# First attention layer: probabilities from stacked products and log rows in place of normalised transposes

## The edit

In the first layer the probabilities are no longer normalised and transposed. For each group of four heads the sums of the exponentials are turned into the negative logarithm (a guess from the bits of the number, then two Newton steps, each with an exponential on ScalarE and two small operations on GpSimd), the negative maximum is added, the result is split into a high and a low row and transposed by VectorE, and four DMAs put the two rows under a stack. The stack holds, per head, three blocks of 32 rows of queries (high, high again, low); the matching key stack holds key high, key low, key high and two rows of ones. One product of 98 rows per head, 77x512, then gives the transposed logarithm of the probabilities in `t_ps`, and the copy to `pT` becomes an exponential. The query stack is filled per group by twelve DMAs from tile to tile, eight issued by GpSimd and four by ScalarE. The transposed unit comes five slots after the slot of its number (before four), the values product of the first layer seven (before six). The first layer's keys carry the scale, the waits for the context stage's stores move to the front of the attention stage, and in the last slots some parts of the tail projection move.

```diff
+    T_LAG = (5, 4)
+    PV_LAG = (7, 8)
+    STACK = 3 * D + 2
-                pe.wait_ge(prob_done, 10 * m + 2 * g + 2)
-                        mm = nc.tensor.transpose(t_ps[0:WIN, hh, t * P:(t + 1) * P], e[:, g, at:at + WIN], ident[:])
+            def log_probs(m, mp, i, layer):
+                g, hp = divmod(i, 2)
+                ring = (mp * G + g) % 2
+                if hp == 0:
+                    pe.wait_ge(qs_in[ring], 2 * stack_count(m, mp, g))
+                    pe.wait_ge(qs_again[ring], stack_count(m, mp, g))
+                    pe.wait_ge(lse_in, 16 * (P // BLK) * (G * m + g + 1))
...
+                for hh in range(2):
+                    h = 2 * hp + hh
+                    mm = nc.tensor.matmul(t_ps[0:L, hh, :], k_st[0:STACK, g, h * L:(h + 1) * L], q_st[0:STACK, ring, h, :],
+                                          start=True, stop=True)
+                mm.then_inc(t_ready, 1)
+        def negative_lse(pool, m, par, g, layer):
...
+            for step in range(2):
+                pool.wait_ge(log_exp, 3 * q + 2 + step)
+                tt(log_e, log_e, den[:, b], ALU.mult).then_inc(lse_step, 1)
+                pool.wait_ge(lse_step, 6 * q + 2 * step + 1)
+                tt(log_n, log_n, log_e, ALU.subtract).then_inc(lse_step, 1)
...
+            tt(hi, by_head(row_max[:, b]), by_head(log_n), ALU.add).then_inc(lse_step, 1)
+            tt(log_e, row_max[:, b], log_n, ALU.add).then_inc(lse_step, 1)
+            pool.wait_ge(lse_step, 6 * q + 6)
+            tt(lo, by_head(log_e), hi.bitcast(F32), ALU.subtract).then_inc(lse_done, 1)
+        def stack_queries(queue, m, par, g, copies, landed):
+            ring = (par * G + g) % 2
+            for r, hl in copies:
+                for h in range(HG):
+                    queue.dma_start(q_st[r * D:(r + 1) * D, ring, h].bitcast(F32),
+                                    q_hl[h * D:(h + 1) * D, hl, g].bitcast(F32)).then_inc(landed[ring], 16)
+        def stack_from_pool(pool, m, par, g, layer):
+            pool.wait_ge(q_lo, G * m + g + 1)
+            if not (isinstance(m, int) and m == 0 and g < 2):
+                pool.wait_ge(t_ready, 10 * m + 2 * g - 2)
+            if not first(m, g):
+                pool.wait_ge(gate_done, G * m + g)
+            nc.gpsimd.tensor_tensor(gate, gate, gate, ALU.mult).then_inc(gate_done, 1)
+            stack_queries(pool, m, par, g, ((0, 0), (1, 1)), qs_in)
 # GpSimd, in each slot
-                    if u := s_unit(*a):
+                    if u := lse_unit(*a, lag=3):
+                        negative_lse(pool, *u)
+                    if u := stack_unit(*a):
+                        stack_from_pool(pool, *u)
+                    if (u := s_unit(*a)) and u[3] == 1:
                         normalise(pool, *u)
 # ScalarE
+                    if u := lse_unit(*a, lag=3):
+                        log_guess(m, mp, g)
...
-                        nc.scalar.activation(buf[0:WIN, 2 * hp:2 * hp + 2, :], t_ps[0:WIN], ACT.Copy).then_inc(t_copied, 1)
+                        rows, what = ((L, ACT.Exp), (WIN, ACT.Copy))[layer]
+                        nc.scalar.activation(buf[0:rows, 2 * hp:2 * hp + 2, :], t_ps[0:rows], what,
+                                             bias=log_c[0:rows, 1:2] if layer == 0 else 0.0).then_inc(t_copied, 1)
+                    if u := lse_unit(*a, lag=3):
+                        log_step(u[0], u[2])
...
+                        stack_queries(nc.scalar, m, mp, g, ((2, 0),), qs_again)
 # VectorE
+                    if u := lse_unit(*a, lag=3):
+                        transpose_lse(*u)
                     if su and su[3] == 0:
                         key_sums(*su)
-                        key_sums_inverse(*su)
 # SyncE, before the input loads of the slot
+                    if u := lse_unit(n, par, cur, prev, slot, lag=3):
+                        place_lse(sp, *u)
```

More of the change, by code:

```diff
@@ L19 @@
+import math
 from contextlib import ExitStack
+from dataclasses import dataclass
 import concourse.bass as bass
@@ L45 @@
 EPS = 1e-12
+LOG_UNIT = math.log(2.0) / 2 ** 23
+LOG_BIAS = math.log(2.0) * (127 - 0.043)
 WIN = 96
@@ L55 @@
 PASSES = ((0, 0), (0, 1), (1, 0))
+K_RING = 3
+@dataclass
+class ContextStores:
+    k_out: list
+    v_out: list
+    g_out: object
+    w1_out: list
+    k_units: int = 0
+    v_units: int = 0
 def program(nc, xT, ctxT, mask, L0_WqT, L0_WkT, L0_WvT, L0_WoT, L0_bo, L1_Wq, L1_Wk, L1_Wv, L1_Wkip, L1_Wvip,
@@ L620, in attention_block @@
         pipT = sb("pipT", [P, HT, BLK])
-        e = sb("e", [P, G, E_ROW])
+        e0 = sb("e0", [P, E_ROW])
+        with ExitStack() as early:
+            q_st = early.enter_context(nc.sbuf_tensor("a_q_st", [P, 2, HG, S], F32R))
+            k_st = early.enter_context(nc.sbuf_tensor("a_k_st", [P, G, GL], F32R))
+        e14 = sb("e14", [P, G - 1, E_ROW])
+        prod = sb("prod", [P, HT, L])
+        e = [e0[:]] + [e14[:, g] for g in range(G - 1)]
         pT = [sb(f"pT{i}", [P, HG, S]) for i in range(2)]
@@ L690, in s_unit, with t_units, lse_unit, stack_unit @@
             return of(*a, lag=1, count=2 * G)
-        def t_unit(*a):
-            return of(*a, lag=4, count=2 * G)
+        def t_units(*a):
+            return [u for layer in range(2) if (u := of(*a, lag=T_LAG[layer], count=2 * G, layers=(layer,)))]
+        def lse_unit(*a, lag):
+            return of(*a, lag=lag, count=G, stride=2, layers=(0,))
+        def stack_unit(*a):
+            return of(*a, lag=2, count=G, stride=2, layers=(0,))
         def pv_unit(*a):
@@ L772, in load_keys, with load_key_stack, place_lse, stack_count @@
                              keys[layer][g, rows, :, m - B * layer]).then_inc(key_in[g], 16)
+        def load_key_stack(sp, m, part):
+            g0, g1 = KS_PARTS[part]
+            for r, hl in enumerate((0, 0, 1)):
+                src = keys[0].rearrange("g (h d) e b l -> d (g h) e b l", d=D)[:, HG * g0:HG * g1, hl, m]
+                dst = k_st[r * D:(r + 1) * D, g0:g1].rearrange("p g (h l) -> p (g h) l", l=L)
+                sp.dma_start(dst.bitcast(F32), src).then_inc(ks_in[part], 16)
+        def place_lse(sp, m, par, g, layer):
+            sp.wait_ge(lseT_done, G * m + g + 1)
+            rows = q_st[3 * D:STACK, (par * G + g) % 2].rearrange("p h (t q r) -> p (h t) q r", t=NT, r=BLK)
+            for q in range(P // BLK):
+                sp.dma_start(rows[:, :, q, :].bitcast(F32), pipT[q * BLK:q * BLK + 2]).then_inc(lse_in, 16)
+        def stack_count(m, par, g):
+            return 8 * HG * G * (m - par) + 16 * HG * ((par * G + g) // 2 + 1)
         def load_gram(sp, r, par):
@@ L801, in pair_view, with softmax_cols @@
             g, tp = divmod(i, 2)
[L802 removed]
+            return e_v[g if layer == 1 else 0][:, 2 * tp:2 * tp + 2, :, 0:keys_of(layer)]
+        def softmax_cols(tile, m, par, i, layer):
+            g, tp = divmod(i, 2)
+            if layer == 1:
+                return tile[:, 0, 0:2 * HG]
+            return tile[:, (par * G + g) % 2, tp * 2 * HG:(tp + 1) * 2 * HG]
         def split_x_lo(pool, n, k, par):
@@ L835, in attention_block, with wait_context_stores @@
         block = ctx.enter_context(nc.Block())
+        def wait_context_stores(queue):
+            for r in range(K_RING):
+                queue.wait_ge(stores.k_out[r], 16 * len(range(r, stores.k_units, K_RING)))
+            for e in range(2):
+                for r in range(2):
+                    queue.wait_ge(stores.v_out[e][r], 16 * len(range(2 * r + e, stores.v_units, 4)))
+            queue.wait_ge(stores.g_out, 16)
+            for i in range(2):
+                queue.wait_ge(stores.w1_out[i], 16)
         @block.sync
         def _(sp):
+            wait_context_stores(sp)
             for g in range(G):
@@ L842, in _ @@
                 load_keys(sp, 0, g, 0)
+            for part in range(len(KS_PARTS)):
+                load_key_stack(sp, 0, part)
             sp.wait_ge(zeroed, 2)
@@ L865, in half @@
                         place_ip(sp, *ip)
+                    if cur == 0 and has_prev and slot in (1, 5):
+                        part = slot // 5
+                        sp.wait_ge(t_ready, 10 * n - 4 * (1 - part))
+                        load_key_stack(sp, n, part)
                     if slot == 4 and cur == 1 and nxt == 1:
@@ L958, in half @@
                         evac_o(*u)
-                    if u := t_unit(*a):
+                    for u in t_units(*a):
                         m, mp, i, layer = u
@@ L989, in exponentials @@
                                      ACT.Copy).then_inc(att_done, 1)
-                act.wait_ge(rden_done, 10 * m + i)
+                if not first(m - B, i):
+                    act.wait_ge(rden_done, 10 * (m - B) + i)
+                if isinstance(m, int) and m == B and tp == 0 and g in (1, 2):
+                    act.wait_ge(t_ready, 10 * B - (2, 0)[g - 1])
                 for b in range(2):
@@ L1041, in key_sums, with transpose_lse @@
                 dve.wait_ge(exp_done, c)
```

(31 more changed lines are left out.)

144 lines of the change are left out of this document (98 added, 46 removed).

## What the kernel has to compute

```python
def layer0(x, ctx):                      # per head: q (512,32), k and v (77,32)
    q, k, v = x @ Wq.T, ctx @ Wk.T, ctx @ Wv.T
    probs = softmax(q @ k.T / sqrt(32))
    return (probs @ v) @ Wo.T + bo + x

def layer1(x, ctx, mask):                # ctx split into text (73) and ip (4)
    probs_t = softmax(q @ k_text.T / sqrt(32))
    sem = l2norm(probs_t @ ctx_text) @ l2norm(ctx_ip).T
    probs_ip = softmax(q @ k_ip.T / sqrt(32) + 0.5 * sem) * mask
    return (probs_t @ v_text + probs_ip @ v_ip) @ W_out + b_out + x
```

## Where the time went without the edit

| | |
|---|---|
| time, median of 3 runs | 1275.45 us (1275.0 to 1275.99) |
| the profiled execution's own time | 1271.33 us |
| its span in the profile | 1269.5 us |
| PE busy | 1235.3 us (97%) |
| DVE busy | 744.0 us (59%) |
| ACT busy | 630.4 us (50%) |
| POOL busy | 445.9 us (35%) |
| granted TensorE clock, mean | 0.996 |
| DMA moved | 123.08 MB |

### Its profile

How to read it: one execution, slowest core, us unless ns; L and a number is a source line. 1 busy time by engine, 2 the same in 40 slices (tenths; PEclk the granted TensorE clock), 3 DMA queues, 4 the chain that set the end, 5 groups by cost and what they waited for, 6 DMA issues and landing times.

```text
span 1269.5 us, 23614 instructions
## 1 busy us (share of the span) xinstructions
PE 1235.3 (97%) x7742; PEld 1029.4 (81%) x7742; DVE 744.0 (59%) x1363; ACT 630.4 (50%) x2013; POOL 445.9 (35%) x391
## 2 busy tenths in 40 slices
PE   8999988999999999999999999999999999999997
PEld 8999976777778777877788888888888888888865
DVE  4324357666566666665456666666666666666654
ACT  4223426444444444444656656555565555656541
POOL 1200015233332423233334453444535444354341
PEclk9999999999999999999999999999999999999999
DMA  6788622232231313135324221312313122121121
GB/s 234 250 304 289 248 55 55 63 101 74 70 98 55 99 46 113 47 104 156 104 80 137 56 91 42 87 30 57 91 42 89 27 68 79 43 89 32 52 78 43
DMA packets 105354, 123.08 MB, mean 97 GB/s; under 512 B 43579, under 2 KB 69163, under 8 KB 104975
## 3 DMA queue, kind: packets, MB, share of 16 engines
q1 hardware_dynamic: 101551, 104.80, 27.1%
q0 software_dynamic: 3680, 16.78, 3.8%
HBM read 82.95 MB, written 37.26 MB: 95 GB/s over the span
## 4 chain that ended last, share of the span: by engine, by line
PE 75%; DVE 4%; ACT 3%; issue 2%; DMA 1%; POOL 1%; SPq 0%; DVEq 0%; ACTq 0%; POOLq 0%
PE a_proj_ps L1261 39%; PE a_t_ps L1203 10%; PE a_s_ps L1180 10%; PE a_o_ps L1238 6%; PE a_t_ps L1219 5%; PE a_g_ps L1219 4%; ACT a_e L994 2%; DMA x1T<-a_outs 1%; PE a_s_ps L1261 1%; DVE a_o_hl L1020 1%; DVE a_prod L1066 1%; POOL x_hl L808 0%; DVE a_e L1036 0%; POOL a_e L816 0%; DVE a_row_max L1034 0%
## 5 line engine op out<-in xcount | busy, mean ns | idle before, releaser
L816 POOL TENSOR_TENSOR a_e<-a_e,a_den 128x616 f32<-128x616 f32 (+1 forms) x160 | 191.2, 1195 | 586.1 <-DVE a_den L1054 586.1
L1261 PE MATMUL a_proj_ps<-x_hl,wq_hl 128*128 128x512 f32 x1200 | 305.1, 398 | 3.4 <-PEq L123 3.2
L1261 PE MATMUL a_proj_ps<-a_o_hl,wo_hl 128*128 128x512 f32 x1155 | 295.4, 400 | 5.6 <-DVE a_o_hl L1020 5.6
L1261 PEld LDWEIGHTS a_proj_ps<-x_hl,wq_hl 128*128 128x128 f32 x1200 | 216.7, 188 | 61.7 <-issue 16.9
L1261 PEld LDWEIGHTS a_proj_ps<-a_o_hl,wo_hl 128*128 128x128 f32 x1155 | 209.4, 189 | 62.7 <-issue 15.1
L967 ACT ACTIVATE a_pT<-a_t_ps 96x1024 f32<-96x1024 f32 x160 | 163.4, 1022 | 157.0 <-PE a_t_ps L1203 89.7
L994 ACT ACTIVATE a_e<-a_s_ps,a_row_max 128x73 f32<-128x73 f32 x640 | 194.2, 337 | 0.0
L1180 PE MATMUL a_s_ps<-a_key_bd,a_q_hl 128*128 128x308 f32 x960 | 174.6, 317 | 4.9 <-issue 2.5
L1203 PEld LDWEIGHTS a_t_ps<-a_ident,a_e 128*96 128x96 f32 x1280 | 142.4, 127 | 41.1 <-issue 30.2
L1203 PE MATMUL a_t_ps<-a_ident,a_e 128*96 128x128 f32 x1280 | 168.3, 275 | 2.1 <-ACT a_pT L967 2.1
L1180 PEld LDWEIGHTS a_s_ps<-a_key_bd,a_q_hl 128*128 128x128 f32 x960 | 139.1, 189 | 12.7 <-issue 7.2
(11 more groups left out here) (103 smaller groups left out, 1332.7 us busy)
## 6 DMA issues: line engine op xcount, KB each, us to landing
a_res<-xT SPq DMA_DIRECT2D x40, 256.0 KB, 3.0
x1T<-a_outs SPq DMA_DIRECT2D x40, 256.0 KB, 3.1
a_xraw<-x1T SPq DMA_DIRECT2D x40, 256.0 KB, 2.8
a_xraw<-xT SPq DMA_DIRECT2D x35, 256.0 KB, 2.8
a_res<-x1T SPq DMA_DIRECT2D x35, 256.0 KB, 3.2
outT<-a_outs SPq DMA_DIRECT2D x35, 256.0 KB, 3.0
keys<-kst SPq DMA_DIRECT2D x20, 308.0 KB, 3.4
a_key_bd<-keys SPq DMA_DIRECT2D x320, 19.2 KB, 2.1
```

The lines of the kernel that those rows point to most:

```text
L816: nc.gpsimd.tensor_tensor(v, v, r.unsqueeze(3).to_broadcast([P, 2, HG, keys_of(layer)]), ALU.mult).then_inc(prob_done, 1)
L1261: mm = nc.tensor.matmul(bank, w[:, a, k, c * P:(c + 1) * P], rhs[:, b, k, :], start=(k == 0 and a == b == 0), stop=(k == k_of - 1 and a == 1))
```

## Forecast, written ahead of the run

TensorE bounds the first layer, with GpSimd as second limit: 46 us saved if TensorE stays the bound (1230 us), but only 8 x 2.2 = 18 us expected, so 1258 us, between 1232 and 1292.

## On the chip

The kernel now needs 2.1% more time.

The changed kernel takes 1301.01 us (median of 4 runs, 1298.11 to 1304.04) where the kernel before takes 1275.22 us: ratio 1.0208, 95% interval 1.0189 to 1.0227. It is slower by 2.1%. The profiled execution took 1304.04 us, with a span of 1302.2 us. What follows is read from profiled executions, whose spans differ by 32.7 us (1302.2 against 1269.5); the medians differ by 25.8 us.

The account below looks back on a forecast made before the run.

Parts of the forecast that it names:

- That TensorE bounds the first layer and a half takes about 57 us: First layer: TensorE busy for 63.98 of 64 us, GpSimd for 20.28; by projection counts a half lasts about 57 us.
- the prediction's counts of projections: First layer: the 64 us stretch counts 165 where a half has 150, which gave the half's length.
- That a unit saves 0.58 us and the layer 46 us if TensorE stays the bound: First layer: per unit, transposes of 1.06 us give way to products of 0.48 us; 80 units, kernel at 1230 us.
- That GpSimd becomes the second limit, 55.5 us a half, of which 35 us are 40 issues: First layer: GpSimd's issues (35 us), logarithms (14 us) and splits (6.5 us) exceed TensorE's 51.5 us a half.
- That VectorE and ScalarE would pass the limit on: First layer: both wait in order for the logarithm, so GpSimd's limit reaches TensorE; a half ends near 55 us.
- That 18 us are gained: First layer: eight halves, each 2.2 us shorter and ending near 55 us.
- The strongest other side, 1297 us: First layer: GpSimd issues of 1.0 us, logarithms of 4 us; a half near 60 us; slower by over 0.2%: 0.32.

## Afterwards

### Why the prediction was wrong

The main cause of the slowdown is the order of ScalarE: four DMAs per group of heads are issued there ahead of the copy of the queries. It issues for about 15 us of each half of 58 us, and the queries for the scores and the steps of the logarithm wait behind that. With these four DMAs left out, the kernel takes 1267.07 us instead of 1301.01 us, faster than the 1275.22 us of before; with the four made one DMA of the same bytes, it takes 1276.3 us. What keeps even the kernel without them from the full gain lies at the two ends of the first layer, told below.

- **That TensorE bounds the first layer and a half takes about 57 us: right.** The halves from the third to the eighth took 57.3 to 57.5 us with TensorE busy throughout (the prediction's counts of projections would give 58.2 us).
- **That a unit saves 0.58 us and the layer 46 us if TensorE stays the bound: right in kind, too large.** A unit of two products takes 0.68 us, not 0.48, against 1.06 us for the transposes; why a product takes longer than one of the projections isn't shown. Without ScalarE's copies four halves took 213.1 us against 229.6 us, with TensorE busy for 212.98 us: 4.1 us a half, 33 us in eight halves.
- **That GpSimd becomes the second limit, 55.5 us a half, of which 35 us are 40 issues: this step failed.** An issue of a 64 KB copy takes 0.50 us there, so 20 us a half; the 0.85 to 0.93 us had been read from loads of 1280 and 1600 KB. The logarithm took 2.9 us, as estimated. With all eight GpSimd copies in place and ScalarE's four left out, TensorE waited for nothing in the middle of the layer. GpSimd's copies do count beside ScalarE's: with those eight left out and ScalarE's four kept the kernel takes 1279.85 us.
- **That VectorE and ScalarE would pass the limit on, with no price for ScalarE's own issues: the step that was missing.** The prediction counts 40 issues on GpSimd and four on SyncE, and none of the 20 a half on ScalarE. They mostly take 0.6 to 0.9 us each, and ScalarE has the query copy, the output copy, two exponentials and the logarithm's steps in the same order. Once a half the scores then wait 1.3 to 2.5 us for the queries, and GpSimd waits 22.4 us in halves 4 to 7 for the first exponential of the logarithm, against 6.4 us without ScalarE's copies.
- **That 18 us are gained: wrong in sign.** In halves 4 to 7 the stops of TensorE (12.2 us) and the time at 1.2 GHz (6.0 us more of busy time for the same work) take the 16.5 us gained and 1.6 us more. The rest of the loss is at the ends of the layer: 11.2 us in halves 1 and 2, 3.8 us in half 3, 9.7 us in the half in which the second layer's weights are loaded, 5.9 us in the next. Without ScalarE's copies these four are 9.6, -3.5, 2.3 and 2.4 us.
- **The strongest other side, 1297 us, came near the time by luck, by another cause.** It had issues of 1.0 us and logarithms of 4 us on GpSimd; they took 0.50 and 2.9 us. The range ended at 1292 us, since no term stood for ScalarE, for SyncE at the layer's end, or for the clock.

The clock is a part of this that no busy share shows. Its mean was 0.971 after and 0.996 before, which is 2 x 0.029 x 1302 = 76 us at 1.2 GHz after and about 10 us before. Nearly all of it in the first layer follows a stop of TensorE of 1.38 us or more, though not every such stop is followed by it: after stops of 1.47 and 1.50 us the clock stayed at 1.00.

How the 34 us of ScalarE's copies divide: about 25 us come back by going from four issues to one with the same bytes; the other 9 us are bytes and the remaining issue, not told apart. Moved whole to GpSimd, the copies still cost 19 us (1285.76 us), and to SyncE 26 us (1293.38 us): there the log rows became late. In the Trainium skill, "DMA: Bandwidth & Descriptors", section "Issuing engines are not separate DMA queues", it stands that issuing from several engines saves only the time to initiate the DMA, "which is usually small relative to the DMA itself". For one copy the trace agrees: an issue of 0.6 to 0.9 us on ScalarE beside 4.4 us from issue to landing. Four in a row mostly took 2.4 to 3.9 us, though, ahead of the query copy, and which engine issued them made up to 15 us of difference (1301.01 us from ScalarE, 1285.76 us from GpSimd).

Open: halves 1 and 2 take 107 to 116 us in every run with the stack, also where ScalarE issues none of the copies (107.3 to 111.2 us), against 98.9 us before. There the clock is 0.50 for 24 to 31 us in all between 191 and 226 us, also where the stop of 5.2 us was cut to one of 0.85 us and one of 1.85 us behind it. In the slots without projections TensorE has less to do than before; whether that or the short stops behind keeps the clock down wasn't tried by itself. Open too is half 8, 9.7 us longer than before: it is 1.2 us longer with GpSimd's eight copies left out and 2.3 us with ScalarE's four, and whether by the traffic or by the issues wasn't told apart.

### What to carry to other kernels

Count DMA issues as work of the engine that issues them, in its order, and price them from a DMA of the same shape: twenty small copies a half, issued by the engine that also empties the query bank, cost 34 us, as much as the products gained over the transposes (33 us). Make one DMA of several where the rows allow it, before moving them to another queue, and see that nothing on the critical path stands behind them. In an in-order queue an early wait can cost more than a late issue: putting the log rows first in SyncE's order, behind their wait for VectorE, made the kernel 42 us slower.

### What was not expected of the hardware

- GpSimd issued a 64 KB copy between tiles in 0.50 us, faster than ScalarE (mostly 2.4 to 3.9 us for four) and than SyncE's key loads of 19 KB (mostly 2.5 to 3.7 us for four).
- SyncE's issue of three key-stack loads stretched from 1.6 to 2.8 us to 6.09 us right behind weight loads of 640 KB; ScalarE's four went from 2.5 to 5.01 us at 626 us.
- A stop of TensorE of 2.1 us was followed by products at 1.2 GHz (1.08 us for two in place of 0.65 us), from 389.0 to 392.4 us; one of 1.47 us at 404 us was not. At the start of the layer the lower level lasted 27 us behind a stop of 5.2 us, while the kernel before, with stops of up to 1.20 us there, kept 2.4 GHz.
